# Leaving out waits that the same engine has already met, in a six-layer banded transformer kernel with a routed tail

**Profile.** How to read it: one execution, slowest core, us unless ns; L and a number is a source line. 1 busy time by engine, 2 the same in 40 slices (tenths; PEclk the granted TensorE clock), 3 DMA queues, 4 the chain that set the end, 5 groups by cost and what they waited for, 6 DMA issues and landing times.

```text
span 1322.3 us, 46954 instructions
## 1 busy us (share of the span) xinstructions
PE 1049.7 (79%) x20080; PEld 725.7 (55%) x20080; DVE 801.6 (61%) x2451; ACT 779.2 (59%) x1419; POOL 404.7 (31%) x544
## 2 busy tenths in 40 slices
PE   1466999999999999988999899977667768887935
PEld 0245666666666666666666666655434335444513
DVE  2466667666666777775666766666477765643111
ACT  5144666666666666656666666665545757566531
POOL 4323233332323323322233333334444422202020
PEclk9578999999999999999999999989768979897957
DMA  4211212213211311131221321200201203010110
GB/s 133 48 51 51 50 52 51 52 51 87 51 37 44 85 46 46 41 85 51 51 52 51 87 52 51 52 11 16 36 14 37 42 12 97 11 50 9 49 56 9
DMA packets 72626, 64.79 MB, mean 49 GB/s; under 512 B 16226, under 2 KB 66914, under 8 KB 72418
## 3 DMA queue, kind: packets, MB, share of 16 engines
q1 hardware_dynamic: 72418, 61.78, 18.4%
HBM read 15.70 MB, written 1.05 MB: 13 GB/s over the span
## 4 chain that ended last, share of the span: by engine, by line
PE 46%; DVE 21%; ACT 14%; issue 8%; POOL 7%; SPq 2%; DMA 2%; POOLq 0%; ACTq 0%; DVEq 0%
DVE mx L1008 9%; PE d L647 7%; PE s L530 6%; PE a L511 5%; ACT probs L802 4%; PE d L730 3%; DVE ztok L1119 3%; PE a L637 3%; PE a L430 3%; PE d L430 3%; PE a L719 2%; PE d L557 2%; PE d L545 2%; PE d L464 2%; ACT L880 2%
## 5 line engine op out<-in xcount | busy, mean ns | idle before, releaser
L802 ACT ACTIVATE probs<-a 128x443 f32<-128x443 f32 (+2 forms) x736 | 358.3, 538 | 251.1 <-PE a L511 247.8
L1008 DVE TENSOR_REDUCE mx<-d 128x2 f32<-128x378 f32 (+1 forms) x768 | 346.4, 508 | 102.7 <-PE d L464 102.6
L530 PE MATMUL s<-probs,vals 128*32 128x189 f32 (+5 forms) x3968 | 193.1, 320 | 14.7 <-ACT probs L802 14.4
L530 PEld LDWEIGHTS s<-probs,vals 128*32 128x32 f32 x3968 | 122.9, 112 | 56.9 <-ACT probs L802 20.1
L511 PE MATMUL a<-qpack,kpack 64*64 64x189 bf16 (+4 forms) x3968 | 141.9, 242 | 0.0
L430 PE MATMUL d<-band,identb 64*64 64x252 bf16 x1152 | 89.6, 301 | 60.1 <-DVE mx L1008 44.5
L464 PE MATMUL d<-kpack,qpack 62*64 62x189 bf16 (+1 forms) x3072 | 128.2, 242 | 0.0
L1005 DVE TENSOR_REDUCE mx<-d 128x1 f32<-128x512 f32 (+7 forms) x256 | 98.3, 445 | 28.5 <-PE d L479 28.1
L1334 POOL TENSOR_SCALAR veps<-mv 128x4 f32<-128x4 f32 x48 | 11.0, 228 | 306.1 <-DVE mv L1109 306.0
L430 PE MATMUL a<-band,identb 64*64 64x252 bf16 x1152 | 83.8, 281 | 18.6 <-ACT probs L802 11.4
L637 PE MATMUL a<-xmid,w 128*128 128x512 f32 x192 | 94.4, 618 | 4.1 <-ACT hid L880 4.1
(11 more groups left out here) (180 smaller groups left out, 1926.4 us busy)
## 6 DMA issues: line engine op xcount, KB each, us to landing
kpack<-kparts SPq DMA_DIRECT2D x168, 128.2 KB, 2.9
qpack<-qparts SPq DMA_DIRECT2D x168, 128.0 KB, 3.2
qpack<-mrows SPq DMA_DIRECT2D x224, 4.0 KB
w<-in_w SPq DMA_DIRECT2D x12, 256.0 KB, 3.8
w<-in_wa SPq DMA_DIRECT2D x12, 256.0 KB, 3.1
w<-in_wb SPq DMA_DIRECT2D x12, 256.0 KB, 3.5
rowt<-in_rowt SPq DMA_DIRECT2D x6, 384.0 KB, 3.6
stream<-in_x SPq DMA_DIRECT2D x4, 256.0 KB, 4.9
```

Source lines behind the costliest of these rows:

```text
L530: mm = pe.matmul(s_ps[32 * j:32 * j + 32, q0:q0 + w - skip], vals[:, u % 2, at:at + 32], probs[:, n % SETS, j, col + skip:col + w], start= ...
L802: act.activation(probs[:, n % SETS, j, 0:width], a_ps[A.bank("exp", u, v, b)][:, 0:width], ACT.Exp, scale=SCALE).then_inc(a_emptied, 1)
L1008: red = dve.tensor_reduce(out[:, 2 * tb:2 * tb + 2], bank[:, 0:2 * width].rearrange("p (t k) -> p t k", k=width), AX.X, ALU.max)
```

**Old kernel.**

| | before |
|---|---|
| median of three runs | 1324.84 us (1324.23 to 1325.89) |
| the profiled execution's own time | 1324.06 us |
| its span in the profile | 1322.3 us |
| TensorE matmul busy | 1049.7 us, 79% |
| VectorE busy | 801.6 us, 61% |
| ScalarE busy | 779.2 us, 59% |
| GpSimd busy | 404.7 us, 31% |
| instructions in the profile | 46954 |
| mean granted TensorE clock | 0.916 |

**Task.**

```python
# stage 1: six layers of banded attention (16 heads of 8) and a feed-forward part of 512
x = _ln(x, norm_in_g, norm_in_b) + pos_emb
for l in range(6):
    q, k, v = projections of x (keys and values with one row of zeros ahead)
    scores = q @ k.T / sqrt(8), where 0 <= q_pos - k_pos <= 125
    x = _ln(x + softmax(scores) @ v @ Wo[l].T + bo[l], ln1_g[l], ln1_b[l])
    x = _ln(x + gelu(x @ W1[l].T + b1[l]) @ W2[l].T + b2[l], ln2_g[l], ln2_b[l])
# stage 2: token mixing with the previous token, r * (relu(xk @ W_k.T)**2 @ W_v.T)
# stage 3: causal attention with a gate by phase; 12 of 16 heads active
# stage 4: a router picks 3 of 8 experts for each sequence; gelu(x @ Wa) @ Wb, weighted
# between the stages: normalisation and residual additions
```

**Patch.** A small class remembers, for each engine's stream and while the program is built, the highest count that the stream has waited for on each semaphore. A wait for that count or a lower one is not emitted. Some waits are put under this test, others are kept as they were. The jobs, their order, the data and all increments of semaphores are the same.

```diff
+class Reached:
+    def __init__(self):
+        self.counts = {}
+
+    def fresh(self, semaphore, value):
+        if value <= self.counts.get(id(semaphore), 0):
+            return False
+        self.counts[id(semaphore)] = value
+        return True
...
         def _(pe):
+            fresh = Reached().fresh
...
             def project(u, name):
...
-                    pe.wait_ge(a_emptied, A.n("norm", u - BATCH, 1))
-                pe.wait_ge(w_loaded[weights_of(u)], loaded(u))
+                    if fresh(a_emptied, A.n("norm", u - BATCH, 1)):
+                        pe.wait_ge(a_emptied, A.n("norm", u - BATCH, 1))
+                if fresh(w_loaded[weights_of(u)], loaded(u)):
+                    pe.wait_ge(w_loaded[weights_of(u)], loaded(u))
...
             def second(u):
...
                 for f in range(CHUNKS):
-                    pe.wait_ge(a_emptied, A.n("hid", u, f))
+                    if fresh(a_emptied, A.n("hid", u, f)):
+                        pe.wait_ge(a_emptied, A.n("hid", u, f))
...
         def _(act):
...
             def exponent(u, v, b):
...
                 if j == 0 and n >= SETS:
-                    act.wait_ge(summed, n - SETS + 1)
+                    if fresh(summed, n - SETS + 1):
+                        act.wait_ge(summed, n - SETS + 1)
                 act.wait_ge(a_filled, A.n("exp", u, v, b))
...
             def high(u, name):
...
-                act.wait_ge(d_filled, D.n(name, u))
-                act.wait_ge(w_loaded[par], loaded(u))
+                if fresh(d_filled, D.n(name, u)):
+                    act.wait_ge(d_filled, D.n(name, u))
+                if fresh(w_loaded[par], loaded(u)):
+                    act.wait_ge(w_loaded[par], loaded(u))
                 if u:
                     act.wait_ge(packed, u * PACKED)
...
             def odd_values(u):
-                act.wait_ge(d_filled, D.n("v", u))
+                if fresh(d_filled, D.n("v", u)):
+                    act.wait_ge(d_filled, D.n("v", u))
...
         def _(dve):
...
             def parts(u, half):
...
                 if n:
-                    dve.wait_ge(a_filled, A.n("parts", (n - 1) // 2, (n - 1) % 2))
+                    if fresh(a_filled, A.n("parts", (n - 1) // 2, (n - 1) % 2)):
+                        dve.wait_ge(a_filled, A.n("parts", (n - 1) // 2, (n - 1) % 2))
...
             def normalise_heads(u, half):
...
                 dve.wait_ge(d_filled, D.n("heads", u, half))
                 if u:
-                    dve.wait_ge(a_filled, A.n("cat", u - 1))
+                    if fresh(a_filled, A.n("cat", u - 1)):
+                        dve.wait_ge(a_filled, A.n("cat", u - 1))
...
             def residual(u, ln):
...
-                        dve.wait_ge(xres_ready, 2 * (u - BATCH) + 2)
+                        if fresh(xres_ready, 2 * (u - BATCH) + 2):
+                            dve.wait_ge(xres_ready, 2 * (u - BATCH) + 2)
...
             def scale_rows(u, ln):
...
                 dve.wait_ge(rstd_ready, n + 1)
                 if n:
-                    dve.wait_ge(a_filled, A.n("norm", (n - 1) // 2, (n - 1) % 2))
+                    if fresh(a_filled, A.n("norm", (n - 1) // 2, (n - 1) % 2)):
+                        dve.wait_ge(a_filled, A.n("norm", (n - 1) // 2, (n - 1) % 2))
                     dve.wait_ge(scaled_ready, n)
...
         def _(pool):
...
             def root(u, ln):
...
                 pool.wait_ge(mv_ready, n + 1)
                 if n:
-                    pool.wait_ge(z_ready, n)
+                    if fresh(z_ready, n):
+                        pool.wait_ge(z_ready, n)
...
             def residue(u, ln):
...
-                pool.wait_ge(z_ready, n + 1)
-                pool.wait_ge(shifts_ready, 2 * (u // BATCH + 1))
+                if fresh(z_ready, n + 1):
+                    pool.wait_ge(z_ready, n + 1)
+                if fresh(shifts_ready, 2 * (u // BATCH + 1)):
+                    pool.wait_ge(shifts_ready, 2 * (u // BATCH + 1))
...
         def _(sp):
...
             def load_max(u, half):
-                sp.wait_ge(a_emptied, A.n("parts", u, half))
+                if fresh(a_emptied, A.n("parts", u, half)):
+                    sp.wait_ge(a_emptied, A.n("parts", u, half))
```

More of the change, by code:

```diff
@@ L439, in wait_maxima @@
                 if needed(D.before("max", u, 2 * couple + 1, tb)):
-                    pe.wait_ge(d_emptied, D.before("max", u, 2 * couple + 1, tb))
+                    if fresh(d_emptied, D.before("max", u, 2 * couple + 1, tb)):
+                        pe.wait_ge(d_emptied, D.before("max", u, 2 * couple + 1, tb))
                 if couple == 0 and tb == 0:
@@ L490, in scores @@
                 if needed(A.before("exp", u, 2 * couple + 1, b)):
-                    pe.wait_ge(a_emptied, A.before("exp", u, 2 * couple + 1, b))
+                    if fresh(a_emptied, A.before("exp", u, 2 * couple + 1, b)):
+                        pe.wait_ge(a_emptied, A.before("exp", u, 2 * couple + 1, b))
                 if couple % 2 == 0 and b == 0:
@@ L519, in weighted @@
                 n = set_of(u, group, b)
-                pe.wait_ge(a_emptied, A.n("exp", u, LANES * group + 3, b))
+                if fresh(a_emptied, A.n("exp", u, LANES * group + 3, b)):
+                    pe.wait_ge(a_emptied, A.n("exp", u, LANES * group + 3, b))
                 if group == 0 and b == 0:
-                    pe.wait_ge(d_emptied, D.n("v", u) if causal(u) else D.n("last", u))
+                    if fresh(d_emptied, D.n("v", u) if causal(u) else D.n("last", u)):
+                        pe.wait_ge(d_emptied, D.n("v", u) if causal(u) else D.n("last", u))
                 if b == 0 and needed(2 * u + group):
-                    pe.wait_ge(s_emptied, 2 * u + group)
+                    if fresh(s_emptied, 2 * u + group):
+                        pe.wait_ge(s_emptied, 2 * u + group)
                 for c, col, w in CAUSAL_BANKS[b] if causal(u) else CHUNK_BANKS[b]:
@@ L538, in project @@
                 if u < BATCH or causal(u):
-                    pe.wait_ge(a_emptied, A.n("rows", u % BATCH, k))
-                else:
-                    pe.wait_ge(a_emptied, A.n("norm", u - BATCH, 1))
-                pe.wait_ge(w_loaded[weights_of(u)], loaded(u))
+                    if fresh(a_emptied, A.n("rows", u % BATCH, k)):
+                        pe.wait_ge(a_emptied, A.n("rows", u % BATCH, k))
+                else:
+                    if fresh(a_emptied, A.n("norm", u - BATCH, 1)):
+                        pe.wait_ge(a_emptied, A.n("norm", u - BATCH, 1))
+                if fresh(w_loaded[weights_of(u)], loaded(u)):
+                    pe.wait_ge(w_loaded[weights_of(u)], loaded(u))
                 if needed(D.before(name, u)):
-                    pe.wait_ge(d_emptied, D.before(name, u))
+                    if fresh(d_emptied, D.before(name, u)):
+                        pe.wait_ge(d_emptied, D.before(name, u))
                 pe.matmul(d_ps[D.bank(name, u)][:, :], wqk[:, weights_of(u), which * P:(which + 1) * P],
@@ L553, in project_v @@
                 if needed(D.before("v", u)):
-                    pe.wait_ge(d_emptied, D.before("v", u))
+                    if fresh(d_emptied, D.before("v", u)):
+                        pe.wait_ge(d_emptied, D.before("v", u))
                 for c in range(NCHUNKS - 1):
@@ L564, in project_last @@
                 if needed(D.before("last", u)):
-                    pe.wait_ge(d_emptied, D.before("last", u))
+                    if fresh(d_emptied, D.before("last", u)):
+                        pe.wait_ge(d_emptied, D.before("last", u))
                 for h in range(2):
@@ L573, in project_phase @@
                 if needed(D.before("phase", u)):
-                    pe.wait_ge(d_emptied, D.before("phase", u))
-                pe.wait_ge(later_loaded, LATER)
+                    if fresh(d_emptied, D.before("phase", u)):
+                        pe.wait_ge(d_emptied, D.before("phase", u))
+                if fresh(later_loaded, LATER):
+                    pe.wait_ge(later_loaded, LATER)
                 for c in range(C8):
@@ L585, in turn_parts @@
                 if needed(A.before("parts", u, half)):
-                    pe.wait_ge(a_emptied, A.before("parts", u, half))
+                    if fresh(a_emptied, A.before("parts", u, half)):
+                        pe.wait_ge(a_emptied, A.before("parts", u, half))
                 pe.wait_ge(mparts_ready, 2 * u + half + 1)
@@ L594, in turn_sums @@
                 if needed(D.before("heads", u, half)):
-                    pe.wait_ge(d_emptied, D.before("heads", u, half))
-                pe.wait_ge(s_emptied, 2 * u + 2)
+                    if fresh(d_emptied, D.before("heads", u, half)):
+                        pe.wait_ge(d_emptied, D.before("heads", u, half))
+                if fresh(s_emptied, 2 * u + 2):
+                    pe.wait_ge(s_emptied, 2 * u + 2)
                 for n in range(2):
@@ L606, in turn_heads @@
```

(93 more changed lines are left out.)

18 lines of the change are left out of this document (12 added, 6 removed).

**Forecast.** TensorE was taken to set the pace in the six banded layers, with 46% of the chain that ended last. From 1324.8 us, 4 x 24 x 0.02 = 1.9 us was subtracted, giving 1323.0 us, range 1316.0 to 1327.0 us.

**Effect.** Run time stayed within half a per cent, down by 0.43%.

| | before | after |
|---|---|---|
| median of 11 runs each | 1325.30 us (1321.60 to 1329.45) | 1321.37 us (1319.98 to 1323.30) |
| after to before | | 0.9957, 95% interval 0.9945 to 0.9969 |
| profiled execution, its span | 1324.06 us, 1322.3 us | 1320.75 us, 1319.0 us |
| TensorE, VectorE, ScalarE busy | 1049.7, 801.6, 779.2 us | 1049.9, 802.9, 778.9 us |
| instructions in the profile | 46954 | 46177 |

By the ratio the kernel became 0.43% faster, 1325.3 x 0.0043 = 5.7 us, between 4.1 and 7.3 us by the interval. The ratio is not the quotient of the two medians, which differ by 3.9 us, 0.30%. The busy times hardly moved. 777 instructions are gone, each of them a semaphore wait that stood alone; another 330 waits that the change leaves out had no instruction of their own, so that it leaves out 1107 in all.

What follows compares the result with a forecast made beforehand.

Steps and rivals of the forecast that it cites:

- the 1.9 us of the sum: Redundant waits standing behind blocking ones: four places in each of 24 units at an estimated 0.02 us, 1.9 us, 0.1%.
- The case named as strongest for slower: Banded layers: engines starting earlier rearrange TensorE's gaps, its granted clock falls by 0.01, costing 3.7 us, 1328.5 us; slower 0.09.
- A met wait is stepped over for next to nothing in a busy engine: On VectorE, ScalarE and TensorE, a satisfied wait is stepped over while the engine works, for 0.00 to 0.02 us.
- One row: TensorE's second feed-forward product: a redundant wait ahead of each quarter, yet 32 passes in one piece of 3.84 us.
- The number of waits: Waits the change leaves out, estimated from the diff: some 900 in all, about a third on TensorE.
- four places in each unit: Residual add, GpSimd's root, normalised rows, queries' high part: a redundant wait behind a blocking one, estimated 0.02 us each.

**Why the time held, though the gain came from another place.**

The prediction gave 1323.0 us, 1316.0 to 1327.0 us, with no change as the likeliest (0.55), faster at 0.36 and a gain of 1.9 us in its sum. The measured 1321.4 us lies in the range, but the gain is real, 0.9957 (0.9945 to 0.9969), and about three times the 1.9 us of the sum. That the time held is in part luck: the range was wide enough for an effect that the sum did not contain. (1324.8 - 1.9 is 1322.9, not 1323.0; nothing hangs on it.) The case named as strongest for slower, a clock lower by 0.01 in the banded layers, did not come: the granted clock there was 0.99 and 0.98 before, 0.99 and 0.99 after.

- **A met wait is stepped over for next to nothing in a busy engine. Right, and measured.** With 619 wait instructions left out on all engines and only the exponentials' one kept, the kernel took 1.0001 (0.9984 to 1.0018) of the time before, and TensorE's lead over before (how much earlier the same matmul starts) did not grow in 16 banded units. One row did not show what it was read for: in the feed-forward product, 3.84 us in both kernels, the waits ahead of the second to fourth quarter each rode on a weight load and were no instructions of their own. The number of waits was put too low: 1107 are left out, 547 of them on TensorE, against an estimated 900 with a third there; 777 of them were instructions of their own, 307 on TensorE.
- **What is exposed is the step over a redundant wait that stands behind a blocking one, four places in each unit at 0.02 us, 1.9 us in all. Here it failed, in mechanism and in size.** The four places named, the residual add, GpSimd's root, the normalised rows and the queries' high part, give nothing together: they were all left out when only the exponentials' wait was put back, and over 16 units, where they should have given 16 x 4 x 0.02 = 1.3 us, TensorE's lead went from 0.11 to 0.03 us. The cost was never that of the redundant wait. No working instruction in these traces carries more than one wait. The redundant one was written first and took that place, so the blocking one stood as an instruction of its own in front. On ScalarE it stood in front of a table load too, which needs neither semaphore.
- **The main cause of the gain: the table load and the exponentials on ScalarE no longer sit behind a separate blocking wait.** The table load of 1.28 us started 0.15 us after the last gelu before and 0.02 us after it now, so it runs while TensorE finishes the scores. That gives 0.13 us in nearly every banded unit (of the 21 loads behind gelus up to 850 us, 19 were held for 0.15 us before, one for 0.43 and one not), and one exponential without a table load gives 0.06 us more. Over the 23 banded units that have the wait and follow another, 23 x 0.19 = 4.4 us, 0.33%, inside the measured interval of 4.1 to 7.3 us. TensorE's lead at 867 us, near the end of the layers, was 4.3 us, but 0.4 us of it came between 703 and 773 us beyond the steps, and came there too with the exponentials' wait put back; so 3.9 us belong to the steps. Leaving out this one wait alone gave 0.9967 (0.9950 to 0.9983).
- **The order of the two waits is the cause, and exchanging them gives more than leaving one out.** With the two waits exchanged and every wait kept, the kernel took 0.9941 (0.9923 to 0.9958) of the time before. Besides the banded units this frees two table loads in the causal units that the change leaves held, because the wait in front of them is not redundant: the exponential started 1.32 us after its scores before and at once when exchanged, and TensorE gained 1.2 us at each.
- **A freed blocking wait pays only where the next wait does not take it back.** TensorE's transposes of the normalised rows started 0.09 us earlier too, and the lead was gone 0.8 us later, at a bank that VectorE's maxima had yet to empty. With their two waits exchanged alone, the kernel took 1.0015 (0.9996 to 1.0033).

The trace of before could have told. In it the table load starts 0.15 us behind the gelus with no work of ScalarE between them, and the diff has the first exponential's two waits in plain sight, the met one first. The prediction looked at what the waits cost that were met, and not at which wait was left to ride on the instruction.

The Trainium skill, "Advanced Engine Details and Errata", section "Sequencer Loop", has engine instructions pushed into a queue, where they wait for their semaphores, while control instructions are executed in the sequencer's own code, and other engine instructions can be read and queued meanwhile. The trace agrees with the first part: a wait riding on the exponential left the table load free to start at 0.02 us. With a wait of its own in front, the load started 0.15 us behind the gelus, right after that wait was met; whether it had been read or queued by then no run here shows.

The Trainium skill, "ScalarE: Activation LUTs", section "What ACT_TABLE_LOAD costs", gives about 1283 ns for the load and about 1380 ns of drain with it. The trace agrees on the load, 1.28 us. It does not show the second part here: from the end of the last gelu to the first exponential it was 318.39 - 317.08 = 1.31 us. The measurement decides.

What stays open: how much the causal units and the experts add after the change. Two table loads behind the experts' gelus started 0.02 us after them instead of 3.7 us, and no step of TensorE's lead could be tied to them. Behind 900 us the two profiles differ in the granted clock (0.83 before and 0.79 after from 900 to 1100 us), and TensorE's lead goes up and down by more than the steps sought. Whether the difference between some 4 us and the 5.7 us of the ratio lies there or in the runs' spread is not shown; the two medians differ by 3.9 us only.

**What to carry to other kernels.**

Ahead of an instruction that waits for several semaphores, write the one that blocks first; look in the built program which of them rides on the instruction, above all where a table load stands between. Here that exchange of two lines gave all of the gain that leaving out 1107 waits gave, and freed two table loads of 1.28 us more, since it also helps where the wait that is met first is not redundant. A wait that is already met costs nothing worth the trouble in a busy engine, unless it pushes the blocking one out of the instruction.

**What the runs showed of the hardware that was not expected.**

A wait that stands alone and blocks delays what is behind it, by more than one that rides on the instruction: 0.06 us for an exponential on ScalarE and 0.06 to 0.09 us for transposes on TensorE. A met one of 0.05 us recorded time on TensorE cost nothing that could be measured: 307 of them left out together, with 312 on the other engines, left the time at 1.0001 (0.9984 to 1.0018). And a table load is held by a wait in front of it although it needs no data, so 1.28 us that could pass beside another engine's work are put behind it: in part in the banded units (0.13 us each), and as a whole at two places of the causal units (1.32 us from the scores to the exponential).
